# Spreading the weight sums and the rounding of weights over more tiles, and moving work between engines

## The edit

The sums are taken in tiles 0 to 2 (32 chunks each), the rounding in tiles 3 to 7 (20, then 19 each). VectorE makes the ternary value alone, by two comparisons with plus and minus half the mean: (w > t) - (w < -t). GpSimd issues all transfers of the weight chunks. The chunks of a tile are placed anew: seven ahead of the rounding of activations, two behind it, four in the loop over heads, the rest at the end; the sums stand likewise in ScalarE's order, with 11 between the query products, 8 in the loop over heads and 13 at the end. The matmul that sums over partitions stands behind the first query pair of tile 3. The transposes of the rounded activations use four banks and not two. The bias product is made in the last tile; GpSimd adds the bias row in the second half, to the reloaded attention result. TensorE's first transposes wait for the identity matrix and not for all constants.

```diff
-WPT = NW * 2 // NT
+NTA = 3
+WA = NW // NTA
-WQ = 5
-WE = WPT - 3 * WQ
+GAPS = (4, 4, 3)
+WB0 = (0, 0, 0, 0, 20, 39, 58, 77, 96)
...
@ SyncE
         def f1_store(i, idx):
-            E.wait_ge(sem["p_f1"], 4 * i + idx + 1)
+            E.wait_ge(sem["v_op"], 8 * i + 2 * idx + 2)
...
@ TensorE
         def kq_tr(n, p):
-            bank = BK(4 + p % 2).bitcast(BF16)
+            bank = BK(4 + p).bitcast(BF16)
...
-        T.wait_ge(sem["ld_c"], 16 * N_CONST)
+        T.wait_ge(sem["ld_id"], 16)
...
-            if i == NT // 2:
-                T.wait_ge(sem["v_op"], 8 * i)
-                T.wait_ge(sem["v_red"], 1)
-                T.matmul(PD[3][:, 0:3], ones[:, :], wsc[:, 0:3], start=True, stop=True).then_inc(sem["t_sum"], 1)
-                T.wait_ge(sem["v_sw"], 1)
             q_pair(0)
...
+            if i == NTA:
+                T.wait_ge(sem["v_op"], 8 * i)
+                T.wait_ge(sem["v_red"], 1)
+                T.matmul(PD[3][:, 0:3], ones[:, :], wsc[:, 0:3], start=True, stop=True).then_inc(sem["t_sum"], 1)
             q_pair(1)
             q_pair(2)
             if i < NT - 1:
                 for p in range(4):
                     kq_tr(i + 1, p)
             q_pair(3)
-            if i == 0:
-                T.wait_ge(sem["ld_wo"], 16 * 8)
-                T.wait_ge(sem["a_v"], 8)
-                for h in range(2):
-                    for c in range(8):
-                        mm = T.matmul(PD[3][:, 512 * h:512 * (h + 1)], bias[:, 18 + c:19 + c].broadcast_to([128, 128]),
-                                      wo[:, c, 512 * h:512 * (h + 1)], start=(c == 0), stop=(c == 7))
-                mm.then_inc(sem["t_bo"], 1)
...
             qk(0)
             qk(1)
+            if i == NT - 1:
+                bias_fold(0)
...
+                if u == 0 and i == NT - 1:
+                    bias_fold(1)
...
@ VectorE
-        def w_clip(cb):
-            ts(s, s, wsc[:, 6 + m:7 + m], 1.0, ALU.mult, ALU.min)
-            V.drain()
-            ts(s, s, -1.0, C23, ALU.max, ALU.add)
+        def w_tern(cb):
+            m = cb // 32
+            w = wst[cb % 2]
+            V.wait_ge(ld_w[cb % 2], 16 * ((NW + cb) // 2 + 1))
+            ts(wlow, w, wsc[:, 9 + m:10 + m], None, ALU.is_lt)
+            if cb >= 2:
+                V.wait_ge(st_w[cb % 2], 16 * (cb // 2))
+            V.drain()
+            V.scalar_tensor_tensor(w8[cb % 2], w, wsc[:, 6 + m:7 + m], wlow, ALU.is_gt, ALU.subtract, saturate=False)
             V.drain().then_inc(sem["v_w"], 1)
+
+        def w_run(i, lo, hi):
+            for cb in range(WB0[i] + lo, min(WB0[i] + hi, WB0[i + 1])):
+                w_tern(cb)
...
                 ln_stats(i + 1)
+            if i > NTA:
+                w_run(i, 0, 1)
+            if i < NT - 1:
+                ln_center(i + 1)
+            if i == NTA:
                 V.wait_ge(sem["a_w"], NW)
...
+                w_run(i, 0, 1)
+            w_run(i, 1, 3)
                 ln_amax()
-            for w in range(6, 9):
-                w_clip(cb + w)
+            w_run(i, 3, 5)
                 ln_scale(i + 1)
-            for w in range(9, 12):
-                w_clip(cb + w)
+            w_run(i, 5, 7)
                 ln_round()
                 for p in range(4):
                     kt_evac(i + 1, p)
-            for w in range(12, 3 * WQ):
-                w_clip(cb + w)
+            w_run(i, 7, 9)
...
             for u in range(2, NU):
                 head(u)
                 tail(u)
...
+                if u >= 4:
+                    w_run(i, 5 + u, 6 + u)
...
+            w_run(i, 13, 15)
             for n in range(4):
-                w_clip(we + 2 * n)
-                w_clip(we + 2 * n + 1)
                 op_evac(2 + n // 2, n % 2)
-            w_clip(we + 8)
+                w_run(i, 15 + n, 16 + n if n < 3 else 20)
...
         def d_evac(i, b):
-            V.wait_ge(ld_f[nd % 4], 16 * (nd // 4 + 1))
+            V.wait_ge(sem["p_f"], nd + 1)
...
@ ScalarE
+        def w_abs(i, lo, hi):
+            if i >= NTA:
+                return
+            for c in range(WA * i + lo, WA * i + hi):
                 S.wait_ge(ld_w[c % 2], 16 * (c // 2 + 1))
                 S.activation(wst[c % 2], wst[c % 2], AF.Abs, accum_out=redc[:, c:c + 1]).then_inc(sem["a_w"], 1)
...
                 if c2 < 3:
-                    for w in range(WQ):
-                        w_chunk(c0 + WQ * c2 + w)
+                    w_abs(i, 4 * c2, 4 * c2 + GAPS[c2])
...
             for u in range(NU):
                 at_evac(u)
...
-            for w in range(3 * WQ, WPT):
-                w_chunk(c0 + w)
+                w_abs(i, 11 + u, 12 + u)
+            w_abs(i, 19, WA)
...
@ GpSimd
-        for i in range(NT):
-            for idx in range(4):
-                f1_bias(i, idx)
+        for c in range(2 * NW):
+            if NW <= c - 2:
+                cb = c - 2 - NW
+                G.wait_ge(sem["v_w"], cb + 1)
+                if cb < 64:
+                    dst = gu8_h[cb % 32][:, 512 * (cb // 32):512 * (cb // 32 + 1)]
+                else:
+                    dst = td8_h[cb - 64]
+                G.dma_start(out=dst, in_=w8[cb % 2].bitcast(BF16)).then_inc(st_w[cb % 2], 16)
+            elif c >= 2:
+                G.wait_ge(sem["a_w"], c - 1)
+            G.dma_start(out=wst[c % 2], in_=wf_h[c % NW]).then_inc(ld_w[c % 2], 16)
...
+        G.wait_ge(sem["v_bo"], 1)
+        for nd in range(4 * NT):
+            G.wait_ge(ld_f[nd % 4], 16 * (nd // 4 + 1))
+            G.tensor_tensor(fo[nd % 4], fo[nd % 4], bot, ALU.add).then_inc(sem["p_f"], 1)
```

More of the change, by code:

```diff
@@ L77, in build_nc @@
     mxs = en(nc.sbuf_tensor("mxs", [128, 32], F32))
-    ARW = 51712
+    ARW = 52224
     ar = en(nc.sbuf_tensor("arena", [128, ARW], F32))
@@ L103, in build_nc @@
     w8 = [A_(51200 + 256 * s, 256).bitcast(FP8) for s in range(2)]
+    wlow = A_(51712, 512).bitcast(BF16)
     ktmp = [KT[:, 1024 * p:1024 * (p + 1)] for p in range(4)]
@@ L116, in build_nc @@
     sil = [A_(46592 + 512 * s, 512) for s in range(2)]
-    Mx = A_(47616, 512)
-    dg = A_(48128, 512)
+    Mx = A_(43008, 512)
+    dg = A_(51200, 512)
     Rb = A_(48640, 512)
@@ L126, in BK @@
         return PD[i // 2][:, 512 * (i % 2):512 * (i % 2) + 512]
-    SEMS = ("ld_c", "ld_wd", "ld_wq", "ld_wu", "ld_wo", "ld_x0", "ld_x1", "ld_x2", "ld_x3",
+    SEMS = ("ld_id", "ld_c", "ld_wd", "ld_wq", "ld_wu", "ld_wo", "ld_x0", "ld_x1", "ld_x2", "ld_x3",
             "ld_xo0", "ld_xo1", "ld_v0", "ld_v1", "ld_v2", "ld_v3", "st_v",
@@ L133, in build_nc @@
             "v_init", "v_stat", "v_xn", "v_kq", "v_kt", "v_q", "v_k", "v_hd", "v_pt", "v_op", "v_bo", "v_red", "v_sw",
-            "v_w", "p_f1",
+            "v_w", "p_f",
             "ld_g0", "ld_g1", "ld_g2", "ld_g3", "ld_g4", "ld_g5", "ld_g6", "ld_g7",
@@ L150, in build_nc @@
     st_o = [sem[f"st_o{s}"] for s in range(4)]
-    N_CONST = 6
+    N_CONST = 5
     def bc_sg(i):
@@ L297, in kq_tr @@
         def kq_tr(n, p):
-            bank = BK(4 + p % 2).bitcast(BF16)
+            bank = BK(4 + p).bitcast(BF16)
             T.wait_ge(sem["v_kq"], 4 * n + p + 1)
-            if p >= 2:
-                T.wait_ge(sem["v_kt"], 4 * n + p - 1)
-            elif n > 1:
+            if n == 0:
+                T.wait_ge(sem["a_xt"], 8)
+                T.wait_ge(sem["a_v"], 8)
+            elif n == 1:
+                T.wait_ge(sem["v_kt"], 4)
+            else:
                 T.wait_ge(sem["a_at"], 8 * (n - 1))
[L304 to L307, removed]
+                T.wait_ge(sem["v_op"], 8 * (n - 1))
             for k in range(8):
@@ L317, in xn_tr @@
                 T.wait_ge(sem["a_xt"], 8 * n + m - 3)
-            elif n == 0:
-                pass
-            elif m < 2:
+            elif n > 0:
                 T.wait_ge(sem["v_kt"], 4 * n + 4)
[L322 to L325, removed]
             bank = BK(4 + m % 4)
@@ L430, in out_proj @@
                     T.wait_ge(sem["a_v"], 8 * (i + 1) + 7 + h)
+                else:
+                    T.wait_ge(sem["v_bo"], 1)
+                if i == 0 and n == 0:
+                    T.wait_ge(sem["ld_wo"], 16 * 8)
                 j = OPJ[idx]
@@ L446, in _ @@
             if i == 0:
+                T.wait_ge(sem["ld_c"], 16 * N_CONST)
                 for p in range(4):
                     kq_tr(0, p)
+            if i == NTA:
+                T.wait_ge(sem["v_op"], 8 * i)
+                T.wait_ge(sem["v_red"], 1)
+                T.matmul(PD[3][:, 0:3], ones[:, :], wsc[:, 0:3], start=True, stop=True).then_inc(sem["t_sum"], 1)
             q_pair(1)
@@ L454, in _, with bias_fold @@
             q_pair(3)
-            if i == 0:
-                T.wait_ge(sem["ld_wo"], 16 * 8)
-                T.wait_ge(sem["a_v"], 8)
-                for h in range(2):
-                    for c in range(8):
-                        mm = T.matmul(PD[3][:, 512 * h:512 * (h + 1)], bias[:, 18 + c:19 + c].broadcast_to([128, 128]),
```

(78 more changed lines are left out.)

## The computation

```python
xn = layernorm(x)                                   # 32768 tokens x 1024, float32
# attention among the 16 heads of one token
q = xn @ Wq + bq
kv = (xn @ Wdown + bdown) @ Wup + bup               # latent of 256; k and v per head
att = softmax(einsum('bthd,btgd->bthg', rope(q), rope(k)) / 8)
a = einsum('bthg,btgd->bthd', att, v) @ Wout + bout
# feed-forward with ternary weights and 8-bit activations
wscale = 1 / clip(mean(abs(w)), 1e-5)               # one per matrix
wt = clip(round(w * wscale), -1, 1) / wscale
xs = 127 / clip(max(abs(x), -1), 1e-5)
xq = clip(round(x * xs), -128, 127) / xs
f = bitlinear(silu(bitlinear(xn, w_gate)) * bitlinear(xn, w_up), w_down)   # bitlinear = xq @ wt
out = x + a + f
```

## Baseline

| | us |
|---|---|
| time, median of 3 runs (lowest to highest) | 3125.91 (3123.62 to 3129.04) |
| time of the profiled execution | 3128.89 |
| its span, slowest core | 3127.0 |
| TensorE busy | 2839.0 (91%) |
| VectorE busy | 1622.2 (52%) |
| ScalarE busy | 974.6 (31%) |
| GpSimd busy | 76.3 (2%) |
| load of a weight chunk, issue to landing (median) | 4.3 |
| first query products in the chain of waits, tiles 0 to 7 | 54, 268, 468, 669, 877, 1099, 1317, 1535 |
| first feed-forward product in the chain | 1777 |

### Its profile

The page is one execution under the profiler, slowest core; times in us unless marked ns, Lnnn a source line. Parts: engine busy times, 40 slices in busy tenths (PEclk is TensorE's granted clock), DMA queues, the critical chain, the costliest instruction groups (busy, mean ns, idle before and its releaser), DMA issues.

```text
span 3127.0 us, 36237 instructions; the slowest of 8 cores (3104.1 to 3127.0 us)
## 1 busy us (share of the span) xinstructions
PE 2839.0 (91%) x11714; PEld 1449.5 (46%) x11714; DVE 1622.2 (52%) x2971; ACT 974.6 (31%) x1657; POOL 76.3 (2%) x36
## 2 busy tenths in 40 slices
PE   7899798897967968968967899999999999999999
PEld 3455363553633634634525444444444444444444
DVE  3453343623444555556346458483746556473835
ACT  2524435335334244244252332221222222121210
POOL 0000000010000000100100000000000000000000
PEclk9999999998988989989978999999999999999999
DMA  7525345242442352451533522221322132222211
GB/s 224 182 81 161 81 150 148 68 161 82 144 127 68 133 174 64 152 168 47 160 109 101 191 81 62 87 83 61 102 75 88 61 104 70 80 84 70 75 61 48
DMA packets 216825, 333.39 MB, mean 107 GB/s; under 512 B 113600, under 2 KB 131264, under 8 KB 215360
## 3 DMA queue, kind: packets, MB, share of 16 engines
q1 hardware_dynamic: 174304, 217.10, 22.1%
q10 hardware_dynamic: 42336, 113.98, 11.8%
HBM read 259.72 MB, written 71.30 MB: 106 GB/s over the span
## 4 chain that ended last, share of the span: by engine, by line
PE 58%; DVE 16%; DMA 8%; ACT 7%; DVEq 5%; issue 4%; ACTq 1%; SPq 1%
PE pd L504 15%; PE pd L434 14%; PE pd L520 12%; DMA arena<-wf 6%; PE pd L373 4%; PE pd L338 4%; PE pd L388 3%; DVEq L824 3%; DVE arena L823 2%; DVE arena L721 2%; PE pd L527 2%; DVE arena L818 2%; DVE arena L822 2%; DVE arena L834 2%; ACT arena L886 1%
## 5 line engine op out<-in xcount | busy, mean ns | idle before, releaser
L504 PE MATMUL pd<-arena 128*128 128x512 bf16 x4096 | 902.1, 380 | 17.3 <-DVE arena L834 7.9
L504 PEld LDWEIGHTS pd<-arena 128*128 128x128 fp8e4 x4096 | 399.0, 98 | 511.7 <-issue 44.9
L373 PE MATMUL pd<-arena 128*128 128x512 f32 x1024 | 451.6, 602 | 8.5 <-ACT arena L947 7.7
L434 PE MATMUL pd<-arena 128*128 128x512 f32 x1024 | 451.6, 599 | 6.2 <-ACT arena L917 6.2
L1014 ACT ACTIVATE arena<-arena 128x512 f32<-128x512 f32 x256 | 161.8, 632 | 913.6 <-DVE arena L818 913.6
L520 PE MATMUL pd<-arena 128*128 128x512 fp8e4 x1792 | 392.5, 379 | 0.0
L434 PEld LDWEIGHTS pd<-arena 128*128 128x128 f32 x1024 | 299.0, 295 | 140.3 <-issue 10.6
L373 PEld LDWEIGHTS pd<-arena 128*128 128x128 f32 x1024 | 197.3, 194 | 254.4 <-issue 253.6
L818 DVE TENSOR_TENSOR arena<-pd,arena 128x512 f32<-128x512 f32 x256 | 176.0, 688 | 200.4 <-PE pd L504 196.6
L520 PEld LDWEIGHTS pd<-arena 128*128 128x128 bf16 x1792 | 175.3, 98 | 209.9
L834 DVE TENSOR_TENSOR arena<-pd,arena 128x512 f32<-128x512 f32 x256 | 176.2, 688 | 52.3 <-ACT arena L1014 52.3
(11 more groups left out here) (105 smaller groups left out, 2134.0 us busy)
## 6 DMA issues: line engine op xcount, KB each, us to landing
arena<-wf ACTq DMA_DIRECT2D x192, 512.0 KB, 4.3
arena<-gu SPq DMA_DIRECT2D x256, 256.0 KB, 2.6
arena<-x SPq DMA_DIRECT2D x64, 512.0 KB, 4.9
vs<-arena SPq DMA_DIRECT2D x32, 512.0 KB, 3.0
arena<-vs SPq DMA_DIRECT2D x128, 128.0 KB, 3.2
f1s<-arena SPq DMA_DIRECT2D x32, 512.0 KB, 3.0
arena<-f1s SPq DMA_DIRECT2D x32, 512.0 KB, 5.3
out<-arena SPq DMA_DIRECT2D x32, 512.0 KB, 3.7
```

The source lines that it names most:

```text
L373: mm = T.matmul(pd[:, 512 * e:512 * (e + 1)], wq[:, k, 128 * c:128 * (c + 1)], xnT[:, k, :], start=(k == 0), stop=(k == 7))
L434: mm = T.matmul(BK(6 + h)[:, :], lhsT, wo[:, c, 512 * h:512 * (h + 1)], start=(c == 0), stop=(c == 7))
L504: mm = T.matmul(BK((2 * n + m) % 5)[:, :], gur[n % RG][:, 1024 * m + 128 * k:1024 * m + 128 * (k + 1)], kqT[i % 2][:, k, :], start=(k == 0 ...
```

## Timing with the edit

Change in run time: -4.8%.

The changed kernel took 2976.47 us (median of three executions, 2973.20 to 2978.54); its ratio to the kernel before is 0.952 with a 95% interval of 0.9498 to 0.9541. In some executions of every kernel here several cores are granted a lower clock and take longer; the comparisons leave these out, and where only part of the cores was undisturbed, the spans of those cores are given.

What follows compares the result with a forecast made beforehand. In the attention half TensorE sets the pace and its waiting can be won. The terms, 96 + 17 - 15 - 5 = 93, minus clock and rest, gave about 100 us off: 3025 us, range 2980 to 3075.

Steps and rivals of the forecast that it cites:

- main term: Tiles 4 to 7: fewer chunks ahead of the transposes of rounded activations take off together 96 us.
- tile 3: Tile 3, attention half: gets 20 chunks and a later sum, minus 5 us; head-loop chunks cost some 3 us more.
- the last tile: Tile 7, end of the attention half: 20 us off, less some 3 us for chunks in the head loop.
- the feed-forward half, booked at nothing: Second half of the kernel: bound by its own products and stays as it is.
- the rounding tiles: Tiles 4 to 6: seven chunks, not twelve, before the transposes of rounded activations; about 23 us off each.
- The 7 us more in tile 4: Start of tile 4: no longer waits for the sums, some 7 us more off.
- the tiles that take the sums: Tiles 1 and 2: the same 24 chunks stand between last head and key products, so little changes.
- the bias product and the start: Start: loses the 13.9 us bias product to the last tile's idle time and part of the 17.9 us constants wait: 17.
- The four chunks in the head loop: Head loop: four chunks per tile, two VectorE passes each (about 2 us), cost some 3 us in each of five tiles.
- The way to slower: Weight transfers: if each GpSimd issue costs 3 us more, engines wait in every tile, about 3190 us; slower 0.09.

## Review

### Why the prediction was right in its main term and too small in its sum

**The cause.** The time fell from 3125.9 to 2976.5 us (ratio 0.952, 0.9498 to 0.9541) because VectorE and ScalarE do the weight chunks, and ScalarE its second exponential, at other places in their orders, where TensorE waits less for what stands behind them. Three waits of TensorE fell together from 182 to 52 us over the run: before the transposes of the rounded activations (83.2 to 18.1), the key products (58.7 to 11.6) and the latent products (40.0 to 22.5). With all the orders put back, and the engines, the split over the tiles and the banks left as changed, the slowest of the four cores compared took 3096.2 us against 2977.0: 119 of the 150 us that separate the slowest cores of the two kernels are the order alone (130 of 150 between the fastest).

**Where the sum fell short.** The prediction's terms added up to 93 us, and the spans differ by 150. Tiles 1 and 2 gave 30 us more than booked, tile 3 gave 16 more, the last tile 16 and tiles 4 to 6 together 8; the start with tile 0 gave 3 less, and the feed-forward half, booked at nothing, took 9.

**Right: the rounding tiles.** The prediction said that seven chunks in place of twelve ahead of the rounding of activations would take about 23 us off each of tiles 4 to 6 and some 7 more off tile 4, less 3 us each for chunks in the head loop. They lost 27.6, 23.7 and 23.3 us. In tile 5 TensorE's wait before the transposes of the rounded activations fell from 27.6 to 5.5 us, with the same 181.2 us of work. With twelve chunks put back alone that wait was 22.8 us in tile 5 and 88.2 us over the run, and the kernel took 3035 to 3037 us: the five chunks are 17.3 us of the tile's wait, where the prediction took about 21. The 7 us more in tile 4 were booked in the wrong tile: the wait for the sums, 6.7 us, lay at the end of tile 3, and it is 9.9 us there after the change.

**Wrong: the tiles that take the sums.** The prediction said that tiles 1 and 2 change little, since 24 chunks stand between the last head and the key products before and after. They lost 18.7 and 11.5 us. The step that failed is counting the chunks over the whole stretch, and so booking no change of TensorE's wait for ScalarE before the key products: it was 10.6 and 11.6 us and fell to 0.0 and 4.0. ScalarE's order before, in the stretch from the end of tile 1 into tile 2, shows why; these are the first evacuations of four successive query pairs (start us, us, engine, line; in brackets the idle time before):

```profile
481.57 0.69 ACT L944 ACTIVATE arena<-pd,biast 64x256 f32<-64x256 f32 x1 [22.83 <-PE pd L373]
...
499.57 0.70 ACT L944 ACTIVATE arena<-pd,biast 64x256 f32<-64x256 f32 x1 [0.51 <-ACT arena L879]
...
519.34 0.69 ACT L944 ACTIVATE arena<-pd,biast 64x256 f32<-64x256 f32 x1 [0.51 <-ACT arena L879]
...
537.36 0.68 ACT L944 ACTIVATE arena<-pd,biast 64x256 f32<-64x256 f32 x1 [0.51 <-ACT arena L879]
```

Ahead of the first one ScalarE had been done with its nine chunks and idled 22.8 us. Then five chunks stood in each gap and stretched it to 18.0 to 19.8 us, while a pair of query products takes TensorE 13.75 us. The change moves four chunks of the gaps to the end of the tile, into that idle time; the eight chunks more that such a tile now takes stand in the head loop. With five per gap again and all else as changed, the wait before the key products went from 11.6 to 39.7 us and the kernel took 3019 to 3026 us.

**Missed: ScalarE's order around the exponentials.** The prediction did not speak of the second exponential, which the change moves behind four evacuations of transposed activations. ScalarE had waited there for VectorE's softmax step while TensorE waited for the evacuations. In tile 1 of the kernel before (L968 is the exponential, L905 the evacuations):

```profile
363.09 0.42 ACT L968 ACTIVATE arena<-arena 128x256 f32<-128x256 f32 x1 [2.49 <-DVEq L729]
363.41 2.03 ACT L905 COPY arena<-pd 128x512 f32<-128x512 f32 x4
```

and of the kernel after, where the evacuations (L896) no longer wait for it:

```profile
332.46 2.02 ACT L896 COPY arena<-pd 128x512 f32<-128x512 f32 x4
335.04 0.42 ACT L955 ACTIVATE arena<-arena 128x256 f32<-128x256 f32 x1 [0.56 <-DVEq L730]
```

With the old order put back alone, the wait before the latent products went from 22.5 to 40.3 us (40.0 before the change), and the kernel took 3002 to 3014 us (ratio 0.96, 0.9533 to 0.9667): some 25 us that the sum didn't have.

**Too small: the last tile.** The prediction took 20 us off it, less 3 for the head loop. It lost 32.8 us, although it took in 15.5 us of the bias product. TensorE's wait for ScalarE before the key products there, 21.1 us, is gone; the prediction did not name it. Before the change ScalarE had five chunks to round in each gap between the query products. With the rounding on ScalarE at the new places, three per gap, this wait was 3.4 us; with the old orders and the ternary values made by VectorE alone it was 2.5 us. So either half of the change nearly removes it.

**Wrong: the bias product and the start.** The prediction booked 17 us for taking the bias product out of tile 0 and for the shorter wait for constants. Tile 0 did get 18 us shorter, but with the product put back into tile 0 alone the time stayed where it was (2959.3 to 2975.2 us on six cores, against 2954.6 to 2977.0 on eight): in tile 0 it covers waits before the key products that otherwise show (11.6 us over the run on the core profiled), and in the last tile it is 15.5 us of work of which about half is hidden (TensorE's wait for VectorE before the products of attention weights and values is 9.4 us with it there and 17.1 without). The wait for constants was replaced by one for the down weights, whose load took 23.5 us among more transfers; the query products of tile 0 began at 58.5 us and not at 54.4. That the earlier weight loads delay it is likely, and wasn't tried.

**Small, and as said.** The four chunks in the head loop were to cost 3 us per tile: the wait before the output products rose by 2.3 us in tile 5, and the products behind it by 1.7.

**Wrong: tile 3.** Booked at 8 us longer (5 for its 20 chunks and the later sum, 3 for the head loop), it was 8 us shorter. It takes no sums any more, and TensorE's wait of 10.3 us for ScalarE before the key products is gone. The wait for the sum over partitions is still there, 9.9 us in place of 6.7.

**The way to slower did not happen.** It rested on transfers issued by GpSimd costing 3 us more each. A weight chunk landed 4.7 us after its issue by GpSimd, against 4.3 us from ScalarE's queue (medians). The Trainium skill (DMA: Bandwidth & Descriptors, section Specifications) gives about 1 us to the first byte from GpSimd and about 0.6 us from SyncE and ScalarE. The medians here differ by as much, but that the queue is the reason isn't shown: the loads of the input, which SyncE issues in both kernels, went from 4.9 to 5.7 us.

**The engines.** With the rounding on ScalarE again at the new places, the waits before the transposes of the rounded activations and before the key products stayed (22.3 and 10.0 us over the run, 18.1 and 11.6 with VectorE alone), and the ratio was 0.9579 (0.951 to 0.9647), which does not exclude that of the full change. So the move to VectorE gave little at the new places. At the old ones something besides the order matters: with all orders put back 20 to 31 us of the gain remained, and the wait before the key products was 29.0 us in place of 58.7. Of that difference 10.3 us are in tile 3, which takes no sums any more, and 18.6 in the last tile (21.1 us before, 2.5 then), where ScalarE no longer had rounding to do between the query products. This reading is from the traces; no run took these waits by themselves. Nor did any run put the issue of the transfers back on ScalarE or the transposes back into two banks, so what these two gave isn't shown. What the higher clock gave back was not separated either.

### What to carry to other kernels

Work that fills the gaps of an in-order engine is priced by gap: compare what stands between two releases with the time that the waiting engine takes for the same stretch, not the sum over the tile, and look for idle time of the same engine a few instructions earlier. Read every reordering in a diff, also a swap of two lines that no one mentions: here it was worth about 25 us. Before booking a product that moves off a stretch as gain, ask which other engine used that time to catch up.

### What the runs showed of the hardware

GpSimd's additions of the bias row stand in the feed-forward half after the change, and instructions of VectorE take longer beside them. Close to the end, VectorE and GpSimd after the change (start us, us, engine, line; one more instruction of each kind ahead for comparison):

```profile
2916.77 0.43 DVE L807 TENSOR_SCALAR arena<-arena 128x512 bf16<-128x512 f32 x1
2917.11 0.68 DVE L865 TENSOR_TENSOR arena<-arena 128x512 f32<-128x512 f32 x1
...
2918.04 5.20 POOL L1032 TENSOR_TENSOR arena<-arena 128x1024 f32<-128x1024 f32 x2 [25.52 <-DMA arena<-f1s]
2918.21 2.83 DVE L865 TENSOR_TENSOR arena<-arena 128x512 f32<-128x512 f32 x1
2921.12 2.41 DVE L807 TENSOR_SCALAR arena<-arena 128x512 bf16<-128x512 f32 x1
```

While GpSimd's two additions run (5.20 us), the product of two tensors takes 2.83 us and not 0.68, the rounding 2.41 us and not 0.43: 4.1 us more on VectorE. TensorE, whose last products wait for that rounding, idles 1.48 us for it. The feed-forward half got 9.3 us longer in all; no run took the additions out of it, so their share is not shown. TensorE's wait before the gate and up products that VectorE ended went from 7.9 to 14.5 us. Over that half the running maximum (two inputs from on-chip memory) went from 683 to 769 ns on average, while the products that read one input from the matmul accumulators stayed at 686 to 688 ns. The Trainium skill (SBUF — State Buffer, section SBUF: two separate sides) says that VectorE, with two inputs there or in a two-port mode, and a GpSimd instruction that reads there exclude each other from a shared pair of ports for a whole instruction; these lengths agree with it.
